# A macaron block on one core: VectorE's expert selection and combine interleaved with attention, value projections two blocks earlier

**Profile.** One profiled execution on the slowest core, in us unless ns is written; L12 is line 12 of the kernel. 1 busy time (PEld: TensorE's weight loads), 2 busy tenths in 40 slices (PEclk: granted clock), 3 DMA queues, 4 the chain that ended last, 5 costly groups with the idle time before them and its releaser, 6 DMA issues.

```text
span 407.6 us, 14666 instructions
## 1 busy us (share of the span) xinstructions
PE 375.7 (92%) x5164; PEld 352.1 (86%) x5164; DVE 267.0 (65%) x794; ACT 222.2 (55%) x530; POOL 170.8 (42%) x185
## 2 busy tenths in 40 slices
PE   7889999999999977889998699999999999999976
PEld 6889999999989955768777587779999999999975
DVE  4876766666786545687558258767587656875464
ACT  1232466666655547667676454863556666664321
POOL 3647267001783077733641100773007707700472
PEclk9699999999999999879899686778999999999999
DMA  8981123323431125400003111111123433431232
GB/s 250 355 348 57 55 80 109 100 64 85 112 105 53 32 60 143 121 10 3 4 2 81 42 33 31 56 54 42 28 54 105 130 98 98 123 89 32 72 79 77
DMA packets 48268, 35.37 MB, mean 87 GB/s; under 512 B 5328, under 2 KB 45520, under 8 KB 47952
## 3 DMA queue, kind: packets, MB, share of 16 engines
q1 hardware_dynamic: 43824, 25.70, 21.3%
q0 software_dynamic: 4096, 8.40, 7.3%
q10 hardware_dynamic: 288, 0.42, 0.3%
HBM read 16.67 MB, written 14.29 MB: 76 GB/s over the span
## 4 chain that ended last, share of the span: by engine, by line
PE 77%; DVE 6%; issue 5%; ACT 4%; POOL 3%; DMA 3%; SPq 2%; POOLq 0%; DVEq 0%
PE ps L675 24%; PE ps L659 24%; PE ps L728 8%; PE ps L747 7%; PE ps L705 4%; ACT prob L492 3%; POOL got L373 3%; PE ps L642 2%; PE ps L593 2%; SPq L245 2%; DVE act L1034 1%; PE ps L585 1%; DMA x<-x_in 1%; PE ps L623 1%; PE ps L631 1%
## 5 line engine op out<-in xcount | busy, mean ns | idle before, releaser
L675 PE MATMUL ps<-w,act 128*128 (+1 forms) x992 | 133.3, 278 | 4.9 <-DVE act L1034 4.8
L675 PEld LDWEIGHTS ps<-w,act 128*128 128x128 f32 x992 | 120.7, 192 | 7.3 <-DVE act L1034 6.0
L466 ACT ACTIVATE th<-ps 128x512 f32<-128x512 f32 x124 | 74.0, 597 | 95.4 <-PE ps L659 92.7
L1034 DVE SCALAR_TENSOR_TENSOR act<-th,ps 128x512 f32<-128x512 f32 x124 | 85.1, 687 | 40.0 <-ACT th L466 38.1
L659 PE MATMUL ps<-xt,w1u 128*128 128x128 f32 x736 | 98.0, 276 | 2.0 <-issue 1.9
L361 POOL DMA_INDIRECT expert_rows<-xn,slot_i x64 | 61.8, 965 | 82.7 <-DVE slot_i L991 64.4
L373 POOL DMA_INDIRECT got<-expert_out,slot_i x64 | 60.8, 949 | 81.4 <-DMA expert_out<-yall 61.8
L659 PEld LDWEIGHTS ps<-xt,w1u 128*128 128x128 f32 x736 | 89.7, 192 | 4.1 <-issue 4.1
L492 ACT ACTIVATE prob<-ps,nmx 128x96 f32<-128x96 f32 x256 | 61.5, 386 | 28.1 <-DVE nmx L1087 28.1
L458 ACT ACTIVATE w1u<-w 128x512 f32 x92 | 58.0, 630 | 23.5 <-issue 19.3
L728 PE MATMUL ps<-cst,prob 128*96 128x128 f32 x256 | 46.2, 335 | 6.0 <-ACT prob L492 4.7
(11 more groups left out here) (84 smaller groups left out, 303.0 us busy)
## 6 DMA issues: line engine op xcount, KB each, us to landing
xrow<-expert_rows SPq DMA_DIRECT2D x92, 64.0 KB
expert_out<-yall SPq DMA_DIRECT2D x20, 256.0 KB
vwin<-vsb SPq DMA_DIRECT2D x44, 72.0 KB
expert_rows<-zero SPq DMA_DIRECT2D x2, 1472.0 KB, 12.1
w<-w1t SPq DMA_DIRECT2D x1, 2048.0 KB
w<-w2t SPq DMA_DIRECT2D x1, 2048.0 KB
expert_rows<-xn,slot_i POOLq DMA_INDIRECT x64
got<-expert_out,slot_i POOLq DMA_INDIRECT x64, 2.6
```

What stands on the lines that cost most here:

```text
L466: s.activation(th[:, k, :], ps[:, H_BANK + k, :], ACT.Tanh, scale=0.5).then_inc(th_ready, 1)
L675: last = pe.matmul(ps[:, Y_BANK + i % 2, 0:D], act[:, i % 2, c * P:(c + 1) * P], w, start=(c == 0), stop=(c == KCH - 1))
L1034: v.scalar_tensor_tensor(act[:, k, :], th[:, k, :], 1.0, ps[:, H_BANK + k, :], ALU.add, ALU.mult).then_inc(act_ready, 1)
```

**Old kernel.**

- time, median of 3 runs: 411.07 us (410.34 to 415.82)
- the profiled execution's own time: 409.52 us
- its span: 407.6 us
- TensorE busy, share of the span: 375.7 us, 92%
- VectorE busy: 267.0 us, 65%
- ScalarE busy: 222.2 us, 55%
- GpSimd busy: 170.8 us, 42%
- mean granted TensorE clock: 0.937 of full
- share of the chain that ended last: PE 77%, DVE 6%, issue 5%, ACT 4%

**Computes.**

```python
x = x + 0.5 * ffn(layernorm(x))       # with the same weights in both places
x = x + attention(layernorm(x))
x = x + 0.5 * ffn(layernorm(x))

def ffn(x):                            # x as (2048, 128)
    shared = silu(x @ shared_w1.T) @ shared_w2.T
    top_k_gates, top_k_idx = top_k(x @ gate_w.T, 2)
    gates = scatter(softmax(top_k_gates), top_k_idx)
    h = einsum('td,ehd->teh', x, experts_w1)
    selected = einsum('ted,te->td', einsum('teh,edh->ted', silu(h), experts_w2), gates)
    return shared + selected

def attention(x):                      # 32 chunks of 32 tokens per batch
    q, k, v = (x @ Wq.T + bq) / sqrt(8), x @ Wk.T + bk, x @ Wv.T + bv
    probs = softmax(mask(chunks(q) . [previous, own, next chunk of k]))
    return probs . [previous, own, next chunk of v]
```

**Modification.**

- VectorE's routines for choosing experts, for slots and for gates are split into single steps. The wait that followed each step now stands ahead of the step that needs the result. In attention these steps, and the combine, are no longer done in a lump after the block's residual, but dealt out between the block's maxima, copies and the four steps of the residual.
- The routing of batch 0 is spread over blocks 10 to 14: logits taken in 10, both choices over 11 and 12, slots through 13, and the experts of the tiles and the gates in 14.
- The value projections of batch 1 move from block 8 to block 6, the queries and keys from blocks 6 and 7 to blocks 7 and 8, the second half's transposes and the logits one block up within TensorE's order, the ranks later in block 12.
- The window copies of batch 0 are issued before the last two stores of expert results of the first layer. Each third of the window copies of batch 1 waits for the scores of a certain block.

```diff
-            def windows(b, h, paced):
+            def windows(b, h):
                 sp.wait_ge(v_ready, 2 * (b + 1))
                 if b and h:
                     sp.wait_ge(o_ready, HALF)
                 for part in range(3):
-                    if paced:
-                        sp.wait_ge(s_ready, b * TILES + h * HALF + part - 1)
+                    if b:
+                        sp.wait_ge(s_ready, TILES - 1 + h * HALF + part)
                     window_part(b, h, part)
                 window_edge(b, h)
...
             routed_tiles(0, 1)
+            sp.wait_ge(pad_set, 3)
+            for h in range(2):
+                windows(0, h)
             last_stores(0, 1, GROUPS[4:])
-            sp.wait_ge(pad_set, 3)
-            for h in range(2):
-                windows(0, h, False)
-            windows(1, 0, False)
-            windows(1, 1, True)
+            for h in range(2):
+                windows(1, h)
...
             def first_side(blk):                 # TensorE
                 if blk == 6:
                     pe.wait_ge(half_copied, 2 * A_B1 + 2)
+                    value_proj(A_B1, 1, 0, SIDE_ATTN)
+                if blk == 7:
+                    pe.wait_ge(v_ready, 4)
                     query_proj(1, 0, SIDE_ATTN)
-                if blk == 7:
+                if blk == 8:
                     pe.wait_ge(k_ready, 3)
                     query_proj(1, 1, SIDE_ATTN)
-                if blk == 8:
+                if blk == 9:
                     pe.wait_ge(k_ready, 4)
-                    value_proj(A_B1, 1, 0, SIDE_ATTN)
-                if blk == 9:
-                    pe.wait_ge(v_ready, 4)
                     turn_half(R1B0, 0, 0, SIDE_ATTN)
-                if blk == 11:
+                if blk == 10:
+                    pe.wait_ge(half_copied, 2 * R1B0 + 1)
+                    turn_half(R1B0, 0, 1, SIDE_ATTN)
+            def second_side(blk):
+                if blk == 5:
+                    pe.wait_ge(half_copied, 2 * A_B1 + 1)
+                    turn_half(A_B1, 1, 1, SIDE_ATTN)
+                if blk == 6:
+                    pe.wait_ge(v_ready, 3)
+                    value_proj(A_B1, 1, 1, SIDE_ATTN)
+                if blk in (7, 8):
+                    pe.wait_ge(q_taken, blk - 4)
+                    key_proj(1, blk - 7, SIDE_ATTN)
+                if blk == 10:
                     pe.wait_ge(half_copied, 2 * R1B0 + 2)
                     logits(R1B0, 0, SIDE_ATTN)
                 if blk == 12:
                     pe.wait_ge(logits_taken, 3)
                     ranks(2, SIDE_ATTN)
-            def second_side(blk):
-                if blk == 5:
-                    pe.wait_ge(half_copied, 2 * A_B1 + 1)
-                    turn_half(A_B1, 1, 1, SIDE_ATTN)
-                if blk in (6, 7):
-                    pe.wait_ge(q_taken, blk - 3)
-                    key_proj(1, blk - 6, SIDE_ATTN)
-                if blk == 8:
-                    pe.wait_ge(v_ready, 3)
-                    value_proj(A_B1, 1, 1, SIDE_ATTN)
-                if blk == 10:
-                    pe.wait_ge(half_copied, 2 * R1B0 + 1)
-                    turn_half(R1B0, 0, 1, SIDE_ATTN)
...
             def step(ins):                       # VectorE
                 steps[0] += 1
                 ins.then_inc(dve_step, 1)
+
+            def settle():
                 v.wait_ge(dve_step, steps[0])
...
+            def side_2(blk):
+                if blk == 1:
+                    combine(0, 1, 0)
+                if blk == 2:
+                    combine(0, 1, 2)
+                if blk == 3:
+                    combine(0, 1, 4)
+                if blk == 4:
+                    combine(0, 1, 7)
+                if blk == 6:
                     v.wait_ge(vwin_in[0], 16 * WINDOW_DMAS)
                     v.wait_ge(vwin_in[1], 16 * WINDOW_DMAS)
                     values(1, 0, SIDE_ATTN)
                 if blk == 11:
-                    first_logit(2, SIDE_ATTN)
+                    hit_ranks()
+                if blk == 12:
+                    choice(1)
+                    add_choices()
+                if blk == 13:
+                    tiles_up_to()
+                    tile_ends()
+                if blk == 14:
+                    tile_expert(0)
...
+            def side_8(blk):
+                if blk == 1:
+                    combine(0, 1, 1)
+                if blk == 2:
+                    combine(0, 1, 3)
+                if blk == 3:
+                    combine(0, 1, 5)
+                    norm_var(A_B1, 1, 0)
+                    combine(0, 1, 6)
...
+                if blk == 10:
+                    take_logits(2, SIDE_ATTN)
+                if blk == 11:
+                    where_top(1)
+                if blk == 12:
+                    rounded_count(2)
+                if blk == 13:
+                    integer_slots(0)
...
             def attn_block(blk):
                 maxima(blk, 0, 1)
+                side_0(blk)
                 maxima(blk, 1, 2)
+                side_1(blk)
                 maxima(blk, 2, HG)
+                side_2(blk)
                 if blk >= 1:
                     copy_prob(blk - 1, 3)
+                side_3(blk)
                 copy_prob(blk, 0)
+                side_4(blk)
                 if blk >= 2:
-                    residual(blk - 2)
-                if blk in COMBINED_IN:
-                    for t in range(*COMBINED_IN[blk]):
-                        combine(0, 1, t)
...
-                routed_sides(blk)
+                    inverse_sums(blk - 2)
+                    side_5(blk)
+                    scale_mix(blk - 2)
+                    side_6(blk)
+                    add_mix(blk - 2)
+                    side_7(blk)
+                    mixed_stats(blk - 2)
+                side_8(blk)
```

More of the change, by code:

```diff
@@ L508, in first_side @@
                     copy_half(A_B1, 1, 0, SIDE_ATTN)
-                if blk in (6, 7):
-                    queries(1, blk - 6, SIDE_ATTN)
-                if blk == 9:
-                    copy_half(R1B0, 0, 0, SIDE_ATTN)
+                if blk in (7, 8):
+                    queries(1, blk - 7, SIDE_ATTN)
+                if blk in (9, 10):
+                    copy_half(R1B0, 0, blk - 9, SIDE_ATTN)
             def second_side(blk):
@@ L517, in second_side @@
                     copy_half(A_B1, 1, 1, SIDE_ATTN)
-                if blk in (6, 7):
-                    keys(1, blk - 6, SIDE_ATTN)
-                if blk == 10:
-                    copy_half(R1B0, 0, 1, SIDE_ATTN)
+                if blk in (7, 8):
+                    keys(1, blk - 7, SIDE_ATTN)
             def attn_block(blk):
@@ L561, in _ @@
                 attn_block(blk)
-                if blk == 12:
+                if blk == 13:
                     exp_gap(2)
@@ L898, in norm_var @@
                 step(last)
+                settle()
                 v.tensor_scalar(vare[:, ts], mv[:, ts, 1], EPS, None, ALU.add).then_inc(vare_ready, 1)
@@ L912, in _, with take_logits @@
             rank = const("rank").unsqueeze(1).to_broadcast([P, TILES, NEXP])
[L914 to L924, removed]
+            def take_logits(r, banks):
                 v.wait_ge(logits_ready, r + 1)
@@ L927, in first_logit, with top_value, where_top @@
                  .then_inc(logits_taken, 1)
[L928 to L934, removed]
+            def top_value(r, k):
+                if k == 0:
+                    v.wait_ge(logits_taken, r + 1)
+                else:
+                    settle()
+                step(v.tensor_reduce(top[:, k, :], logit[:, :, :], AX.X, ALU.max))
+            def where_top(k):
+                settle()
+                step(v.tensor_tensor(hit[:, :, :], logit[:, :, :], over_experts(top[:, k, :]), ALU.is_equal))
@@ L936, in second_logit, with hit_ranks, best_rank, choice @@
+            def hit_ranks():
+                settle()
+                step(v.tensor_tensor(hit[:, :, :], hit[:, :, :], rank, ALU.mult))
+            def best_rank():
+                settle()
+                step(v.tensor_reduce(best[:, :], hit[:, :, :], AX.X, ALU.max))
+            def choice(k):
+                settle()
+                step(v.tensor_tensor(onehot[:, k], rank, over_experts(best[:, :]), ALU.is_equal))
+            def drop_first():
+                settle()
                 step(v.scalar_tensor_tensor(logit[:, :, :], onehot[:, 0], -3.0e38, logit[:, :, :], ALU.mult, ALU.add))
-                top_logit(1)
@@ L939, in both_choices, with add_choices, first_logit, first_choice @@
-            def both_choices():
-                first_with_it(1)
+            def add_choices():
+                settle()
                 v.tensor_tensor(chosen[:, 0:TILES, :], onehot[:, 0], onehot[:, 1], ALU.add).then_inc(chosen_ready, 1)
                 v.tensor_tensor(gap[:, :], top[:, 1, :], top[:, 0, :], ALU.subtract).then_inc(gap_ready, 1)
-            def gates(r, b):
+            def first_logit(r, banks):
+                take_logits(r, banks)
```

(209 more changed lines are left out.)

6 lines of the change are left out of this document (2 added, 4 removed).

**Outcome.** The kernel now needs 0.8% more time.

| | before | after |
|---|---|---|
| time, median of 20 runs | 412.96 us (409.79 to 417.95) | 416.79 us (411.38 to 424.40) |
| ratio to the kernel before | | 1.008, 95% interval 1.0049 to 1.0111 |
| the profiled execution's own time, its span | 409.52 us, 407.6 us | 411.38 us, 409.5 us |

The changed kernel is slower by 0.8%.

A forecast was written before the change was run, and what follows sets the result against it. The prediction took TensorE to bound the kernel in attention. It summed a gain of 8 us, a 4 us stall in block 1 and 3 us for late slots (-8 + 4 + 3, about -1 us) to 410 us, range 404 to 415.

The forecast's parts named there:

- gain of 8 us: Attention, batch 1: block 10 gains 4 us, block 11 gains 2, blocks 12 and 13 about 1 each.
- the late slots: End of attention: slot numbers a block later start the scatter near block 14, holding up the first routed row some 3 us.
- the stall in block 1: Gather starts near 157 us; the first combine, ahead of VectorE's copy, stalls VectorE and then TensorE about 4 us.
- the wait for the copied values in block 10: Block 10's mix: values projected two blocks earlier land in time, so its 3.03 us wait for their window copies goes.
- The forecast's measure: Attention: a block whose matmuls flow takes about 6.3 us; longer ones have TensorE waiting or then at a lower clock.
- The other way out that was named: Strongest rival: the two stalls also lower the clock behind them, ending slower, near 415 us; slower by over 2% got 0.06.

**Why the prediction was wrong.**

The forecast was 410 us, a loss of 1 us against the kernel before, with a range up to 415; the changed kernel took 416.79 us, ratio 1.008 to the kernel before. That it would stay within 2% held.

**The main cause.** The change makes two delays, and in the profiled executions they take back more than the 7.0 us that the change gains in attention (5.5 and 4.25 us). Copies of values into windows were put ahead of the last two stores of expert results in SyncE's queue, so that the gather came 5.4 us late and a combine that had been placed ahead of VectorE's copies stopped attention in block 1; with the stores put back alone the kernel took 411.09 us, ratio 0.992. And the slot numbers were finished a block later, so that a scatter of a fixed length ran past the end of attention; with the slots finished a block earlier alone it took 411.98 us, ratio 0.990. With both undone it took 409.64 us, ratio 0.982 (0.9945 by the medians, so how far the two add is open). Either one alone decides the sign of the change, and they are about equally large, 1.6% and 1.8%.

**The sum.** The forecast added a gain of 8 us, a stall of 4 in block 1 and 3 for the late slots to -8 + 4 + 3, about -1 us. In the profiled executions the three came to -7.0, +5.5 and +4.25, and the rest of the kernel to -0.9: the span grew by 1.9 us, from 407.6 to 409.5. All three terms missed to the same side.

**Right: the stall in block 1.** It was forecast at 4 us. VectorE waited 4.32 us for the first gathered rows, TensorE 4.56 us behind it, and block 2 began 5.5 us later against block 0 (18.5 against 13.0 us). With the stores put back it began 4.4 us sooner (14.1). The other 1.1 us is block 1 at a granted clock of 0.50 (1.00 before), which began ahead of the wait and came without it too: in the kernel before with only the value projections moved, block 2 began at 14.0. With the stores put back block 2 took 9.78 us instead of 7.94, so that 2.6 of the 4.4 were left at block 3's scores. The order of the queue alone, in the kernel before, gave a ratio of 1.0048 (1.0013 by the medians): most of the cost needs the combine ahead of the copies, as the forecast had it.

**Right in kind, too small: the late slots.** They were priced at 3 us, as a wait. Attention's last mix began 2.0 us earlier than before (275.93 against 277.92), and the first transposes of the next layer 2.26 us later (286.48 against 284.22): 4.25 us lost in between, of which 2.02 is the wait for the first routed row and 2.0 the slower units behind it, at a granted clock of 0.70 against 1.00 before. With the slots earlier, both went: no wait, and 1.00 behind it. Two traced executions had the wait, and took 5.25 us from the row to those transposes; five without it took 3.25 to 3.27, and one, with both delays undone, 4.34 at a granted clock of 0.65. So the slower units go with the wait, but came once without it.

**The step that failed: the gain of 8 us, summed over blocks 10 to 13 as if the other blocks kept their time.** Those blocks did gain 9.0 us, and the wait for the copied values in block 10 went as forecast. But block 5 took 0.6 us more, block 6 0.6, block 9 1.8 and block 14 1.7, 4.7 in all, and with 1.1 gained in blocks 2 to 4 and 1.6 in block 15 attention from block 2's scores to its last mix gained 7.0 (117.8 to 110.85 us). That is in the fastest execution of twenty. In the traced executions of other versions of the change that stretch took 110.8 us with the slots finished earlier, but 115.9 with the stores put back and 115.6 with both delays removed: 1.8 and 1.4 us of it in block 2, and on balance the rest where other blocks ran at a lower granted clock (block 10 took 12.04 us at 0.70 with both removed). The median of the kernel with both delays removed lies only 2.3 us below the kernel before (409.64 against 411.91), and its ratio 1.8%. So 8 us of gain stood for something between 2 and 7. The forecast's measure, that a block takes 6.3 us unless TensorE waits or runs at a lower clock, also left out the projections, which the change moves: before, blocks 7 and 8 held some and took 7.5 and 7.7 us at a granted clock of 1.00.

**The other way out that was named came half true.** The forecast said that the time would end near 415 us if the two stalls lowered the clock behind them. Behind the wait for the routed row the granted clock was 0.70, and that part of the late slots, 2.0 us, should have been priced with the wait. Behind the stall in block 1, block 2 ran at a granted clock of 0.50 from end to end (0.80 before) and block 3 at 1.00. The Trainium skill, "TensorE: Matmul & The Clock Gate", section "What's actually happening", has the gate pass half of the pulses or all of them by how busy the engine has been; the granted clocks of 0.50 and of 1.00 agree with the two levels. But that the stall lowered the clock is not shown: block 1 was at 0.50 ahead of it, and without the stall block 2 ran at 0.51 with the stores put back, and at 0.50 in the kernel before with only the value projections moved.

**The levels.** The kernel before was given at 411.07 us from 3 runs and has 412.96 over 20, so 1.9 of the 6.8 us between forecast and result are its own. The medians of the two kernels differ by 3.8 us and the profiled executions by 1.9; the other 1.9 us stand in executions that were not profiled.

**What stays open.** Blocks 9 and 14 ran at 0.79 and 0.50 in the traced execution of the change; with the slots earlier the same block 9 ran at 1.00 and took 6.36 us. Why one execution is granted the full clock in a block and another is not, no run here shows. Nor do the traces place what the times give for the stores: the medians give about 6 us (from 1.009 to 0.995 of the kernel before), and at block 3's scores the traces have 2.6.

**What to carry to other kernels.**

An operation that waits for a distant engine belongs behind those that the bottleneck waits for on the same engine: with the late gather alone and the combine behind the copies the kernel came out at 1.0048 (1.0013 by the medians), and with the combine ahead of the copies undoing the late gather was worth 1.6%. Before a step is spread over later blocks, follow what it releases: sixteen transfers, their landing and a row load took 23.6 us whatever attention did, so what their start lost came out at their end. A gain read block by block from one execution is not yet a gain of the kernel: the same stretch of attention took 110.8 to 115.9 us in the traced executions of five versions of the change. Where TensorE will wait, price the granted clock of the work behind the wait too: 5.25 instead of 3.25 us here.

**What the runs showed of the hardware.**

A window copy held SyncE's queue for 0.60 us, with 0.04 between two, with one of 1.72, so that 26 of them kept the queue for 17.9 us (136.37 to 154.3); the two stores behind them took 1.13 us together. The Trainium skill, "DMA: Bandwidth & Descriptors", section "Anatomy of one DMA — SWDGE (gpsimd) path", puts the sequencer's dispatch at about 50 ns and nearly all of a fixed 2 us into completion. The landing of the last store (2.55 us from its issue) and of the last transfer of the scatter (2.78 us) are near the 2 us; the 0.60 us that a copy held its queue is far above 50 ns, but these copies are issued by SyncE and are not on the page's path.

A block of attention without projections or logits, in which TensorE did not wait long, took 5.8 to 6.2 us at a granted clock of 1.00 and 7.8 to 8.0 us at 0.50, and executions of one kernel spread by 0.9% (the order of the queue alone) to 3.7% (both delays undone, where the fastest took 401.15 us at a mean clock of 0.962 and the slowest 416.18 us at 0.918).
